# Eight of the sixteen shared tiles behind the expert tiles, and the hidden rows' turn first in TensorE's step

## The diff under test

Tiles 0 to 7 of the loop are now the first eight shared tiles, 8 to 27 the expert tiles and 28 to 35 the other eight shared tiles. POOL's schedule of row gathers is drawn up for that. After the last expert tile is stored, the first pair's rows are gathered into a buffer of their own (`gat_first`), and the four combines of that pair stand in steps 40 to 43 of the loop on DVE. In each step PE does the turn of the hidden rows first, then the gate product, then the turn of tile i, then the down product. The last shared weight is split into its parts in steps 2 and 3 of the first mix, the first pair's type chunks come in steps 5 to 15, and the eight chunks of a pair come in another order (first-layer chunks of both sequences, then the second-layer chunks by halves), with the waits on them to match. The bias is loaded early, the gate weights of the mix later.

```diff
 MT = NT + ST
+NF = NT // 2
+NE = NF + ST
 HS = 6
...
     rr = Area(keep.at + 3 * 16384)
+    gat_at = Area(rr.at)
+    gat_first = gat_at.put("gat_first", [P, 2 * TP, D], F32)
     xg = rr.put("xg", [P, ST, QW], BF16)
+    assert gat_at.at <= rr.at
     ys = rr.put("ys", [P, TE, D], F32)
...
+    def gat_of(p):
+        return gat_first if isinstance(p, int) and p == 0 else gat
+
     z_hi = Area(r4.at - 2 * KD * PR * 4).put("z_hi", [P, KD, PR], F32R)
...
-        if g < NT:
+        if g < NF:
             return "shared", 0, g
-        return "expert", (g - NT) // TE, (g - NT) % TE
+        if g < NE:
+            return "expert", (g - NF) // TE, (g - NF) % TE
+        return "shared", 0, g - ST
+
+    def expert(g):
+        return NF <= g < NE
+
+    def opens(g):
+
+        return expert(g) and (g - NF) % TE == 0
     def mixed(g):
-        return g >= NT and (g - NT) % TE == MID
+        return expert(g) and (g - NF) % TE == MID
...
-    CHUNK_AT = (1, 2, 4, 5, 7, 8, 10, 11)
+    CHUNKS = ((0, 0), (0, 1), (1, 0), (1, 1), (0, 2), (1, 2), (0, 3), (1, 3))
+    LAST_AT = (2, 3)
+    COMBINE_AT = 40
+
+    def chunk_at(p):
+        return (5, 6, 8, 9, 11, 12, 14, 15) if isinstance(p, int) and p == 0 else (1, 2, 4, 5, 7, 8, 10, 11)
...
         def y_store(g):
-        for g in range(NT, MT):
+        for g in range(NF, NE):
             y_store(g)
+        sp.wait_ge(q.xt_ps, KD)
...
         def types(p):
+            vs = []
             for b in range(2):
                 sp.sem_inc(q.sync_held, 1)
-                v = sp.value_load(a["types"][0:1, ds(2 * p + b, 1)], min_val=0, max_val=4)
-                for m in range(4):
-                    c = 4 * b + m
-                    if c >= 2:
-                        need(sp, q.tsp, 8 * p + c - 1)
-                    elif isinstance(p, int) and p == 0:
-                        sp.wait_ge(q.s_lo, 7 + c)
-                    else:
-                        sp.wait_ge(q.tsp, 8 * p + c - 1)
-                    if m < 2:
-                        src = a["wi"][ds(v, 1), :, m, :].rearrange("e p f -> (e p) f")
-                    else:
-                        src = a["wo"][ds(v, 1), :, 4 * (m - 2):4 * (m - 2) + 4, :].rearrange("e p k d -> (e p) (k d)")
-                    sp.dma_start(raw[c % 2][:, :], src).then_inc(t_in[c % 2], 16)
+                vs.append(sp.value_load(a["types"][0:1, ds(2 * p + b, 1)], min_val=0, max_val=4))
+            for c, (b, m) in enumerate(CHUNKS):
+                if c >= 2:
+                    need(sp, q.tsp, 8 * p + c - 1)
+                elif isinstance(p, int) and p == 0:
+                    sp.wait_ge(q.s_lo, 7 + c)
+                else:
+                    sp.wait_ge(q.tsp, 8 * p + c - 1)
+                if m < 2:
+                    src = a["wi"][ds(vs[b], 1), :, m, :].rearrange("e p f -> (e p) f")
+                else:
+                    src = a["wo"][ds(vs[b], 1), :, 4 * (m - 2):4 * (m - 2) + 4, :].rearrange("e p k d -> (e p) (k d)")
+                sp.dma_start(raw[c % 2][:, :], src).then_inc(t_in[c % 2], 16)
...
         def rows_of(g, c):
-            if g < NT:
-                return q_all[:, g, c]
-            return xg[:, g - NT, c]
+            if expert(g):
+                return xg[:, g - NF, c]
+            return q_all[:, tile_of(g)[2], c]
...
             need(pe, q.q_tc, g)
-            if g >= NT and (g - NT) % TE == 0:
-                pe.wait_ge(g_in[(g - NT) // TE], 16 * TE)
+            if opens(g):
+                pe.wait_ge(g_in[(g - NF) // TE], 16 * TE)
             for k in range(KD):
...
         for i in range(MT + OUT):
-            for lag, work in ((0, q_turn), (FLIP, gate_up), (DOWN, down3), (TURN, h_turn)):
+            for lag, work in ((TURN, h_turn), (FLIP, gate_up), (0, q_turn), (DOWN, down3)):
                 if late(i, lag) is not None:
...
                 if f == 0:
-                    pe.wait_ge(q.tsp, 8 * p + 8)
+                    pe.wait_ge(q.tsp, 8 * p + 4)
                 for b in range(2):
...
                     pe.wait_ge(q.s_lo, 4 * n + 4)
+            if n == 2 and f % 4 == 0:
+                pe.wait_ge(q.tsp, 8 * p + 6 + f // 2)
             h = ring[st % 3]
...
             if g == 0:
-                act.wait_ge(q.msg, 1)
-            if g >= NT and (g - NT) % TE == 0:
-                act.wait_ge(q.msg, (g - NT) // TE + 2)
+                act.wait_ge(q.msg, 2)
+            if opens(g):
+                act.wait_ge(q.msg, (g - NF) // TE + 3)
             need(act, q.hmul, g)
...
-        act.wait_ge(q.y_ok, NT + ST)
-        for k in range(TE):
-            act.wait_ge(y_out[k], 16 * (E // 2))
-        for k in range(2):
-            s_high(E // 2, k)
-
         def x4_high(p):
...
                     net_out(p, st // KF - 1)
-                if st in CHUNK_AT and (prev or st >= CHUNK_AT[2]):
-                    type_high(p, CHUNK_AT.index(st))
+                if st in chunk_at(p):
+                    type_high(p, chunk_at(p).index(st))
+                if not prev and st in LAST_AT:
+                    if st == LAST_AT[0]:
+                        act.wait_ge(q.xb, 1)
+                    s_high(4, LAST_AT.index(st))
                 if prev and st == 2:
...
         x4_high(0)
-        type_high(0, 0)
-        type_high(0, 1)
         mix(0, False, True)
...
+        def combine(p, j):
+
+            t = TP * p + j
+            v.wait_ge(gath[j], 32 * (p + 1))
+            gat = gat_of(p)
+            row = flat(xs[:, ds(t, 1), :])
+            stt(row, gat[:, 2 * j, :], flat(wts[:, 0:1, ds(t, 1)]), row, ALU.mult, ALU.add).then_inc(q.comb, 1)
+            v.wait_ge(q.comb, 2 * t + 1)
+            stt(gat[:, 2 * j, :], gat[:, 2 * j + 1, :], flat(wts[:, 1:2, ds(t, 1)]), row, ALU.mult, ALU.add).then_inc(q.comb, 1)
+
         def gate_times(g):
...
                     v.wait_ge(q.xs_in, 16)
-                stt(xs[:, g, :], bank[DN][:, 0:D], mst[:, 8, g:g + 1], xs[:, g, :], ALU.mult, ALU.add).then_inc(q.y_ok, 1)
+                stt(xs[:, j, :], bank[DN][:, 0:D], mst[:, 8, g:g + 1], xs[:, j, :], ALU.mult, ALU.add).then_inc(q.y_ok, 1)
             else:
...
                 w_clip(E, CLIP_AT.index(i), 0)
-
-
-        for k in range(2):
-            s_low(E // 2, k)
-
-        def combine(p, j):
-
-            t = TP * p + j
-            v.wait_ge(gath[j], 32 * (p + 1))
-            row = flat(xs[:, ds(t, 1), :])
-            stt(row, gat[:, 2 * j, :], flat(wts[:, 0:1, ds(t, 1)]), row, ALU.mult, ALU.add).then_inc(q.comb, 1)
-            v.wait_ge(q.comb, 2 * t + 1)
-            stt(gat[:, 2 * j, :], gat[:, 2 * j + 1, :], flat(wts[:, 1:2, ds(t, 1)]), row, ALU.mult, ALU.add).then_inc(q.comb, 1)
+            if COMBINE_AT <= i < COMBINE_AT + TP:
+                combine(0, i - COMBINE_AT)
+
...
                 stt(lo[:, :], bank[HB[st % 3]][:, :], 0.0, hi[:, :].bitcast(F32), ALU.max, ALU.subtract).then_inc(q.h4l, 1)
-                if st in CHUNK_AT and (prev or st >= CHUNK_AT[2]):
-                    type_low(p, CHUNK_AT.index(st))
+                if st in chunk_at(p):
+                    type_low(p, chunk_at(p).index(st))
+                if not prev and st in LAST_AT:
+                    s_low(4, LAST_AT.index(st))
                 if st in (KF + 1, 2 * KF + 1):
...
-        for j in range(TP):
-            combine(0, j)
         x4_low(0)
-        type_low(0, 0)
-        type_low(0, 1)
         mix(0, False, True)
...
-        GATHERS = (2, 1, 1, 1, 1, 1, 1, 1, 1, 1, 1, 1, 2)
+        GATHERS = (1, 1, 1, 1, 2, 1, 2, 2, 1, 2)
         EARLY = ST - sum(GATHERS)
-        SCALES_AT = (7, 9, 12, 14)
+        SCALES_AT = (3, 5, 8, 10)
         hold(q.tsc, 4)
-        row_scales(0, NT, q_all[:, :, D:D + 2], wscale[:, 0:1, 0:1].broadcast_to([P, NT, 1]))
+        for first, t in ((0, 0), (NE, NF)):
+            row_scales(first, NF, q_all[:, t:t + NF, D:D + 2], wscale[:, 0:1, 0:1].broadcast_to([P, NF, 1]))
         hold(q.inv_ok, 1)
...
             for n in range(2 * TP):
-                g.indirect_dma_start(gat[:, n, :], None, y_d, bass.IndirectOffsetOnAxis(ap=gidx[:, n:n + 1], axis=0)).then_inc(gath[n // 2], 16)
+                g.indirect_dma_start(gat_of(p)[:, n, :], None, y_d, bass.IndirectOffsetOnAxis(ap=gidx[:, n:n + 1], axis=0)).then_inc(gath[n // 2], 16)
...
             hold(q.comb, 2 * TP * (p + 1))
-            even = gat[:, :, :].rearrange("p (j k) d -> p j k d", k=2)[:, :, 0, :]
+            even = gat_of(p)[:, :, :].rearrange("p (j k) d -> p j k d", k=2)[:, :, 0, :]
             tt(xs[:, ds(TP * p, TP), :], even, bias_b[:, :].rearrange("p (a d) -> p a d", a=1).broadcast_to([P, TP, D]),
...
-        hold(q.y_ok, NT + ST)
+        hold(q.y_ok, NE)
         for k in range(TE):
...
         gather_rows(0)
-        hold(q.g1_in, 48)
+        hold(q.bias_in, 16)
         add_bias(0)
```

More of the change, by code:

```diff
@@ L109, in _program @@
     consts = keep.put("consts", [P, 8], F32)
+    bias_b = keep.put("bias_b", [P, D], F32)
+    gidx = keep.put("gidx", [P, 2 * TP], U32)
```

(44 more changed lines are left out.)

## What the kernel has to compute

```python
c = lora_ffn(x, ids)                       # the first stage: per-sequence experts of low rank
shared_out = bit_mlp(c, shared_gate_w, shared_down_w)
top_k_weights, top_k_indices = top_k(softmax(rmsnorm(c) * gate_norm_w @ gate_w.T), 2)
for e in range(8):                         # capacity 2048 / 8 * 1.25 = 320 tokens per expert
    routed += w_keep[:, e] * bit_mlp(c, expert_gate_w[e], expert_down_w[e])
x = x + routed + shared_out
# then a mix of three nets on each pair of sequences, and a Fourier filter
s0, s1 = dense(x, swi[0], swo[0]), dense(x, swi[1], swo[1])
eo = dense(x, wi[type_label], wo[type_label])
w = softmax(relu(concat(eo[:, 0], s0[:, 0], s1[:, 0]) @ g1) @ g2)
mixed = eo * w[:, 0] + s0 * w[:, 1] + s1 * w[:, 2]
x = x + real(ifft(fft(mixed) @ w_freq)) + bias
```

## The kernel as it stood

| | before |
|---|---|
| median of 3 runs | 669.1 us (667.13 to 670.63) |
| the profiled execution: its own time, its span | 668.88 us, 667.1 us |
| PE busy | 560.7 us (84%) |
| DVE, ACT, POOL busy | 389.0, 286.5, 186.8 us |
| granted TensorE clock, mean | 0.915 of full speed |

### Profiler output for the unedited kernel

The page is one execution under the profiler, slowest core; times in us unless marked ns, Lnnn a source line. Parts: engine busy times, 40 slices in busy tenths (PEclk is TensorE's granted clock), DMA queues, the critical chain, the costliest instruction groups (busy, mean ns, idle before and its releaser), DMA issues.

```text
span 667.1 us, 9892 instructions
## 1 busy us (share of the span) xinstructions
PE 560.7 (84%) x3253; PEld 465.7 (70%) x3262; DVE 389.0 (58%) x653; ACT 286.5 (43%) x588; POOL 186.8 (28%) x303
## 2 busy tenths in 40 slices
PE   0699999996746666887359999999999999999993
PEld 0598989895612343454248899878998899878983
DVE  2547878776857767886354552484346553383314
ACT  2355656656137655885223423452244422342210
POOL 2254646504136445664261014000230010000000
PEclk9999999997856978998759999899999999799986
DMA  6633444354602310111443302230232120230000
GB/s 197 209 119 103 146 139 139 91 144 142 203 23 75 99 49 9 36 56 57 139 154 109 127 1 64 78 113 27 77 88 93 63 94 0 64 126 2 32 1 31
DMA packets 31356, 58.68 MB, mean 88 GB/s; under 512 B 7890, under 2 KB 19252, under 8 KB 31188
## 3 DMA queue, kind: packets, MB, share of 16 engines
q1 hardware_dynamic: 26916, 50.50, 23.4%
q0 software_dynamic: 2176, 5.52, 3.3%
q10 hardware_dynamic: 2224, 2.16, 1.0%
HBM read 52.39 MB, written 5.78 MB: 87 GB/s over the span
## 4 chain that ended last, share of the span: by engine, by line
PE 69%; DVE 11%; issue 7%; ACT 6%; POOL 3%; SPq 1%; DMA 1%; DVEq 0%; ACTq 0%; POOLq 0%
PE bank L754 21%; PE bank L728 14%; PE bank L571 8%; PE bank L735 7%; PE bank L546 4%; PE bank L677 3%; PE bank L696 2%; PE bank L781 2%; PE bank L764 2%; ACT g_sb L967 2%; DVE hf L1328 2%; PE bank L687 2%; ACT m_junk L994 1%; DVE wq L1103 1%; PE bank L483 1%
## 5 line engine op out<-in xcount | busy, mean ns | idle before, releaser
L1444 DVE SCALAR_TENSOR_TENSOR ring_lo<-bank,ring_hi 128x512 fp32r<-128x512 f32 x96 | 66.1, 691 | 133.6 <-ACT ring_hi L1049 133.5
L1049 ACT ACTIVATE ring_hi<-bank 128x512 fp32r<-128x512 f32 x96 | 57.2, 598 | 170.6 <-PE bank L728 102.0
L728 PE MATMUL bank<-x_hi,sw 128*128 128x512 f32 x256 | 93.5, 412 | 1.4 <-DVE x_lo L1374 1.4
L754 PE MATMUL bank<-ring_hi,sw 128*128 128x512 f32 x256 | 92.1, 400 | 0.3 <-issue 0.3
L728 PEld LDWEIGHTS bank<-x_hi,sw 128*128 128x128 f32 x256 | 50.4, 197 | 13.5 <-DVE x_lo L1374 1.8
L754 PEld LDWEIGHTS bank<-ring_hi,sw 128*128 128x128 f32 x256 | 49.2, 192 | 13.6 <-issue 2.4
L1694 POOL TENSOR_TENSOR xs<-gat,bias_b 128x1024 f32<-128x1024 f32 (+1 forms) x4 | 9.6, 2392 | 159.5 <-DVE gat L1369 159.5
L728 PE MATMUL bank<-x_lo,sw 128*128 128x512 f32 x128 | 52.3, 409 | 0.0
L754 PE MATMUL bank<-ring_lo,sw 128*128 128x512 f32 x128 | 51.4, 402 | 0.0
L1438 DVE TENSOR_TENSOR tw_lo<-raw,tw_hi 128x1024 fp32r<-128x1024 f32 x32 | 39.1, 1223 | 5.9 <-ACT tw_hi L1043 5.6
L1328 DVE SCALAR_TENSOR_TENSOR hf<-bank,mst,g_sb 128x512 f32<-128x512 f32 x36 | 27.0, 750 | 23.6 <-ACT g_sb L967 23.6
(11 more groups left out here) (257 smaller groups left out, 1453.5 us busy)
## 6 DMA issues: line engine op xcount, KB each, us to landing
raw<-in_wi SPq DMA_DIRECT2D x16, 512.0 KB, 3.2
raw<-in_wo SPq DMA_DIRECT2D x16, 512.0 KB, 3.5
w_raw<-in_gT SPq DMA_DIRECT2D x10, 512.0 KB, 4.1
w_odd<-in_gT SPq DMA_DIRECT2D x8, 512.0 KB, 4.3
raw<-in_sw SPq DMA_DIRECT2D x8, 512.0 KB, 3.4
w_raw<-in_dT SPq DMA_DIRECT2D x5, 512.0 KB, 3.2
y_d<-ys SPq DMA_DIRECT2D x20, 128.0 KB, 1.7
x_raw<-in_xT SPq DMA_DIRECT2D x4, 512.0 KB, 6.2
```

Of the source, the lines that this page charges most:

```text
L728: last = mm(out[:, :], w[:, k, fs], x[:, k, :], start=m == 0, stop=m == len(seq) - 1)
L754: last = mm(bank[AC[m]][:, cs], w[:, f, ms], x[:, cs], start=f == 0 and t == 0 and b != 1, stop=f == KF - 1 and t == 2, skip_group_check=True)
L1049: fn(ring[st % 3][0][:, :], bank[HB[st % 3]][:, :], ACT.Relu).then_inc(q.h4h, 1)
L1444: stt(lo[:, :], bank[HB[st % 3]][:, :], 0.0, hi[:, :].bitcast(F32), ALU.max, ALU.subtract).then_inc(q.h4l, 1)
```

## Measured

Faster: a run takes 2.9% less time than it did.

The changed kernel takes 649.76 us, median of four runs (648.96 to 650.09), beside 668.79 us, also of four, before. The ratio is 0.9713, 95% interval 0.9687 to 0.9739. The profiled execution took 650.01 us, with a span of 648.3 us.

What follows compares the result with a forecast made beforehand. The prediction saw the cost in GpSimd's idle gap before the gathers and in PE's loop waits for the result emptying the down-projection's bank, with the mix unchanged: 669.1 - 13.3 - 6 = 650 us, range 641 to 658.

Steps and rivals of the forecast that it cites:

- The gap: Between expert loop and mix: shared tiles last let gathers start when GpSimd's last scale chain ends, 13.3 us off the path.
- The order in PE's step: Expert loop: the new order shortens PE's waits for the result emptying the down-projection's bank, 6 us; 15 or nothing at the extremes.
- The forecast way: Expert loop: tile's turn leaves the cycle from that result to the gate product, hidden rows' copy comes sooner, 0.2 us a step.
- the 0.2: Expert loop: expected saving of about 0.2 us a step, over some 30 steps 6 us.
- two causes: PE's loop step: next tile's turn leaves the waiting cycle and hidden rows' copy comes sooner; together about 0.2 us a step.
- The fear that the tile's turn would come late for ACT's copy: Loop: every step as long as the long one, 0.5 us over the mean; with slowed gathers 680 us; slower at all 0.03.
- The sum: Whole kernel: 669.1 - 13.3 (gap) - 6 (order in PE's step) = 650 us.
- the two terms: 13.3 us from the gap behind the loop and 6 us from the order in PE's step, subtracted together.
- The stretch that was left as it is: From the mix's first up-projection on: PE hardly waits, type chunks still split before the step reading them, so no change.

## Afterwards

### Why the prediction was right, and where it looked too little

The main cause of the gain: the gathers that bring the first pair's expert rows back start 18.3 us earlier in the span (308.62 us instead of 326.96), because the wait in front of them is gone and the loop before them is shorter. Of the 19.0 us that the time fell, from 668.79 to 649.76 us, the gap behind the loop gave most, 13.8 us.

- The gap: 13.3 us were forecast, from the idle time of GpSimd in front of the gathers, and from the last gate product to the start of the gathers the trace went from 18.1 to 4.8 us, 13.4 less. The gathers and combines took 16.1 us to the mix instead of 16.5, so hiding them under the loop's tail did not slow them.
- The order in PE's step: 6 us were forecast, 0.2 us a step over some 30 steps, and the loop became 6.1 us shorter, 114.7 to 108.6 us. With the old order put back alone it took 113.4, so 4.8 us are the order's. The remaining 1.3 us are about what two loops with the same code differ by, 1.2 us. The forecast way is there: the wait for the result that empties the bank of the down product comes round sooner, and five steps among the expert tiles take 12.8 us instead of 13.5, 0.15 us a step, with the whole change and with the new order alone. But no row gave the 0.2; the forecast took the steps to alternate at 2.21 and 3.22 us, while the pattern repeats after five (2.21, 3.22, 2.19, 2.80, 3.11), so that the size came out so near is in part luck. The forecast named two causes, the tile's turn leaving the way to the gate product and the hidden rows' copy coming sooner, and both count. With only the hidden rows' turn moved the loop took 112.2 us, but with a wait of 1.99 us for gathered rows in it; over the last 13 steps, free of such waits, it was 33.6 us in the old order, 32.2 with the hidden rows' turn moved and 31.6 with both. What each is worth in the whole loop stays open.
- The fear that the tile's turn would come late for ACT's copy and make every step long did not come true: no step of the five became longer than the longest of before, 3.22 us, and the five together are 0.7 us shorter.
- The sum was right, but the two terms are not what the two parts are worth by themselves, and the prediction did not say so. The new order alone on the kernel before measured 653.2 us, a ratio of 0.977; all of the change but the order measured 653.3 us, the same ratio. From the first gate product to the mix, where the parts act, the order alone took 12.8 us off, the rest alone 14.9, and both together 19.8 (the kernel with the order alone also had a mix 4.5 us shorter, though its code there is that of before). The order does not only shorten the loop, it also shortens the tail behind the last gate product, from 18.1 to 12.6 us, since the turn of the hidden rows, ACT's copy of them and the down product no longer stand in one row; and that tail is what the early gathers would have hidden. With the new order in place and the gathers moved behind the loop again, the gathers waited 4.72 us, not 13, and the kernel took 657.0 us. The rest of the change was measured as one: what its moved weight splits do by themselves, apart from the chunk of the next point, no run shows.
- The stretch that was left as it is: the forecast held that the mix would not change, because all type chunks are split before the step that reads them. They are, but the chunk that now stands in step 9 of the first pair comes ahead of a copy on VectorE that PE needs one step later. PE waits 2.29 us there, and then runs 4.5 us at a granted clock of 0.63. With that chunk one step later the kernel took 645.5 us, a ratio to before of 0.9667 instead of 0.9713, and the mix 319.3 us instead of 323.6. So the change gave back some 3 to 4 us that the forecast did not see. The total shows nothing of it, since the mix of the profiled kernel before was as long, 323.7 us, with a stretch at a granted clock of 0.70 in it; that this stretch makes up for the new wait is likely, but was not shown. The step that failed is thus the mix taken as unchanged, and that the total still came within 1 us of the forecast 650 is luck to that extent.

### What to carry to other kernels

Where two parts of a change shorten the same wait, read what each is worth from a run of it alone, and in the stages where it acts: here 12.8 and 14.9 us made 19.8 together. In an in-order engine's loop, put first in a step the work whose result another engine must pass on, and put nothing between a product that waits and the one that the next wait hangs on. When side work is moved to other steps, look not only at who reads its result but at what stands behind it in the same engine's queue.

### What the hardware showed that was not expected

A wait of 2.29 us inside otherwise dense matmuls was followed by 4.5 us at a mean granted clock of 0.63; of the two levels, 2.4 and 1.2 GHz, that is mostly the lower. The same stretch ran at 1.00 without the wait. With 2.29 + 4.5 x 0.37 = 4.0 us, an estimate from these rows, the wait cost nearly twice its length; the mix without it was 4.2 us shorter. The Trainium skill, "TensorE: Matmul & The Clock Gate", in "HAM oscillation — how this bites in real kernels", tells of products that start cold behind each wait for a transfer; this trace agrees, with those 4.5 us, though here the wait was for a copy on VectorE.

The clock also fell where PE had not waited. Windows of the kernel before, near the start of the fourth pair's mix:
```profile
560.00:570.00 10.00, 10.00 (x71) 9.33 (x70) 3.98 (x7) 3.40 (x7) 0.00 (x0) 1.00 0.00 0
570.00:580.00 10.00, 10.00 (x46) 8.56 (x45) 4.76 (x6) 3.09 (x5) 0.00 (x0) 0.70 0.35 107
```
PE is busy all 20 us, and the clock of the second half is 0.70. In the kernel with only the new order the corresponding stretches show 1.00, with the same instructions in the mix, and its mix is 4.5 us shorter. In the changed kernel the corresponding stretch, 550 to 570 us, shows 0.93 and 0.90. What sets this fall off stays open; differences of some 3 us between two mixes should not be read as an effect of code ahead of them.
